# A graph layer's node pass on one core: flags turned and bias products made at the second tile, a group's last z formed ahead of the next group's first aggregate

## The diff under test

Four places move; no instruction is added or removed. On TensorE the transposes of the next group's flags come ahead of the `z` sum of the second tile instead of the third, and the four bias products of the next group come right behind the second tile's sums instead of ahead of the fourth's. On ScalarE the copy to `flagsT` comes behind the square of the first tile instead of behind the layer norm of the last. On VectorE the next group's first `aggregate` comes behind this group's last `combine` (and the split of the experts' weights) instead of ahead of it.

```diff
@@ ScalarE
             for tile in range(len(tiles)):
                 layernorm(i, tile)
-                if tile == len(tiles) - 1 and i + 1 < NG:
-                    transposed_flags(i + 1)
                 if tile > 0:
                     square(i, tile - 1)
                 elif i > 0:
                     square(i - 1, len(tiles_of(i - 1)) - 1)
+                if tile == 1 and i + 1 < NG:
+                    transposed_flags(i + 1)
             split_high(i)
@@ VectorE
                     degrees(i + 1)
                 if tile + 1 < len(tiles):
                     aggregate(i, tile + 1)
-                elif i + 1 < NG:
-                    aggregate(i + 1, 0)
                 combine(i, tile)
             split_low(i)
+            if i + 1 < NG:
+                aggregate(i + 1, 0)
@@ TensorE
             for tile in range(len(tiles)):
-                if i + 1 < NG and tile == 2:
+                if i + 1 < NG and tile == 1:
                     flag_transposes(i + 1)
-                if i + 1 < NG and tile == len(tiles) - 1:
-                    for ahead in range(len(tiles_of(i + 1))):
-                        bias(i + 1, ahead)
                 add_z(i, tile)
                 if on_pool(tile):
                     add_square(i, tile - 1)
+                if i + 1 < NG and tile == 1:
+                    for ahead in range(len(tiles_of(i + 1))):
+                        bias(i + 1, ahead)
```

## The program it belongs to

```python
h = x
xn = _batchnorm(x, norm1_g, norm1_b)
agg = jax.ops.segment_sum(xn[edge_index[0]], edge_index[1], num_segments=N)
deg = jax.ops.segment_sum(jnp.ones((E,), x.dtype), edge_index[1], num_segments=N)
agg = agg / jnp.maximum(deg, 1.0)[:, None]
conv_out = jax.nn.relu(agg @ W_conv + b_conv)
...
return _batchnorm(conv_out + h_attn + h, norm2_g, norm2_b)
...
x = x + _L0_gnn_ref(_layernorm(x, axis=-1), batch0, edge_index, ...)
x = x + _L0_ffn_ref(_layernorm(x, axis=-1)[None], ...)[0]
```

## Baseline

| what | before |
|---|---|
| median of three executions | 1371.19 us (1367.69 to 1371.64) |
| the profiled execution, its own time | 1369.85 us |
| its span | 1367.8 us |
| busy share of the span: PE, DVE, ACT, POOL | 88%, 66%, 48%, 46% |
| mean granted TensorE clock | 0.959 |
| `z` written by VectorE (L1408), first to last start | 512.3 to 711.9 us |
| highest rate in the span's 40 slices | 368 GB/s |

### Profiler output for the unedited kernel

The page is one execution under the profiler, slowest core; times in us unless marked ns, Lnnn a source line. Parts: engine busy times, 40 slices in busy tenths (PEclk is TensorE's granted clock), DMA queues, the critical chain, the costliest instruction groups (busy, mean ns, idle before and its releaser), DMA issues. The chain is left out here.

```text
span 1367.8 us, 16635 instructions
## 1 busy us (share of the span) xinstructions
PE 1208.4 (88%) x5315; PEld 832.0 (61%) x5315; DVE 905.5 (66%) x2393; ACT 650.7 (48%) x1050; POOL 635.1 (46%) x509
## 2 busy tenths in 40 slices
PE   5978799999899957677783799999999999999998
PEld 1312478777787821111112588888888888888886
DVE  7576677676677535667657777777766677777632
ACT  3364656565566505566551443444444444444441
POOL 5698457777677532233323343333344433333321
PEclk9999999999999978899995899999999999999999
DMA  9999488888787668999841222222233332222111
GB/s 347 368 331 319 134 216 156 142 147 145 144 157 138 87 139 252 340 333 330 288 148 62 92 90 96 93 93 93 93 113 106 130 113 92 92 92 86 53 57 47
DMA packets 116222, 217.24 MB, mean 159 GB/s; under 512 B 14649, under 2 KB 19797, under 8 KB 116144
## 3 DMA queue, kind: packets, MB, share of 16 engines
q1 hardware_dynamic: 98224, 173.72, 36.9%
q0 software_dynamic: 17920, 42.61, 17.4%
HBM read 133.69 MB, written 82.62 MB: 158 GB/s over the span
## 5 line engine op out<-in xcount | busy, mean ns | idle before, releaser
L1707 POOL TENSOR_TENSOR hid_low<-work,hid_high 128x512 fp32r<-128x512 f32 (+1 forms) x80 | 107.9, 1348 | 366.0 <-ACT hid_high L1758 366.0
L468 POOL DMA_INDIRECT gsum<-arena,scatter_at x80 | 130.5, 1632 | 85.4 <-issue 85.1
L2009 PE MATMUL bank<-y_high,w_in_high 128*128 128x512 f32 (+1 forms) x400 | 160.1, 400 | 1.4 <-DVE y_low L1858 1.4
L2050 PE MATMUL bank<-w_out_high,hid_high 128*128 128x512 f32 (+1 forms) x395 | 157.6, 399 | 0.7 <-issue 0.7
L2009 PE MATMUL bank<-y_low,w_in_high 128*128 128x512 f32 (+1 forms) x400 | 156.6, 392 | 0.0
L2009 PE MATMUL bank<-y_high,w_in_low 128*128 128x512 f32 (+1 forms) x400 | 156.6, 392 | 0.0
L1303 POOL TENSOR_TENSOR square_sum<-square_sum,z_square 128x512 f32<-128x512 f32 x39 | 59.8, 1534 | 147.6 <-ACT z_square L1335 147.6
L1008 PE MATMUL bank<-w_high,sum_high 128*128 128x512 f32 x320 | 125.8, 393 | 1.3 <-DVE w_low L826 1.3
L1008 PE MATMUL bank<-w_low,sum_high 128*128 128x512 f32 x320 | 125.9, 394 | 0.0
L1008 PE MATMUL bank<-w_high,sum_low 128*128 128x512 f32 x320 | 125.8, 393 | 0.0
L2050 PE MATMUL bank<-w_out_high,hid_low 128*128 128x512 f32 (+1 forms) x316 | 124.9, 395 | 0.0
(11 more groups left out here) (274 smaller groups left out, 2794.9 us busy)
## 6 DMA issues: line engine op xcount, KB each, us to landing
ring<-in_x SPq DMA_DIRECT2D x55, 1024.0 KB, 9.3
gsum<-zeros SPq DMA_DIRECT2D x20, 1056.0 KB, 13.6
sum_in<-gsum SPq DMA_DIRECT2D x19, 1056.0 KB, 7.8
out<-ring SPq DMA_DIRECT2D x19, 1024.0 KB, 4.3
ring<-zbuf SPq DMA_DIRECT2D x17, 1024.0 KB, 7.6
zbuf<-ring SPq DMA_DIRECT2D x15, 1024.0 KB, 5.4
dst_row<-in_dst SPq DMA_DIRECT2D x39, 128.0 KB, 4.2
zbuf<-z_late SPq DMA_DIRECT2D x2, 1024.0 KB, 11.7
```

Source lines behind the costliest of these rows:

```text
L468: nc.gpsimd.indirect_dma_start(gsum[:, :], bass.IndirectOffsetOnAxis(ap=scatter_at[:, j % 4, b:b + 1], axis=0), rows_out[:, j % 4, b, :], ...
L1707: nc.gpsimd.tensor_tensor(hid_low[:, s, c, 0:width], product[:, c % 2, 0:width], hid_high[:, s, c, 0:width], ALU.subtract).then_inc(hid_lo ...
L2009: last = nc.tensor.matmul(psum[:, 0:width], w[:, k, c * P:(c + 1) * P], m[:, s, k, 0:width], start=(k == 0 and m is y_high and w is w_in_h ...
L2050: last = nc.tensor.matmul(out_bank[tile % 2][0:n, :], m[:, s, k, at], w[:, k, :], start=(k == SH and m is hid_high), stop=(k == order[-1] ...
```

## Expected

The prediction saw no full engine in the node pass: VectorE goes in step with a loop through three engines, DMA second limit. 17 us from 19 groups less 2 to 3 for DMA: 1371 - 14.5, or 1357 us, range 1347 to 1368.

## Measured

The kernel now needs 1.8% less time.

| what | before | after |
|---|---|---|
| median, four executions each | 1370.76 us | 1346.16 us |
| ratio, with its 95% interval | | 0.9821 (0.9800 to 0.9842) |
| the profiled execution: its time, its span | 1369.85, 1367.8 us | 1343.55, 1341.6 us |
| node pass, from the first start of a `combine` (L1408) to the last | 512.3 to 711.9: 199.6 us | 509.5 to 685.3: 175.8 us |
| VectorE's wait for the products (L1395) | 63.9 us | 3.4 us |

The node pass is 23.8 us shorter, and what follows it takes as long as before: from the last combine's start to the end 655.9 and 656.3 us. The pass also starts 2.8 us earlier in this execution, in code that wasn't changed; over all kernels here it starts between 506.4 and 512.9 us.

What follows compares the result with a forecast made beforehand.

Steps and rivals of the forecast that it cites:

- The products come early enough, and the 2.74 us of waiting go: Node pass, VectorE: products made some 3 us earlier and last z ahead of the aggregate, so 2.74 us idle a group go.
- A group now takes 9.36 us and will take 8.45, 0.9 less: Node pass: chain counted from the first z to two aggregates and a combine, about 8.45 us a group; 17 us over 19 groups.
- The sum: Node pass group from the first z: degrees 1.6, transposes and copy until 3.5, last combine until 6.45, then 2.0: about 8.45 us.
- GpSimd's hold: VectorE's degrees instruction of 0.16 us took 1.24 us beside GpSimd's addition; the forecast had degrees done at about 1.6 us.
- ScalarE's early copy holds back the third layer norm: ScalarE: flags copied ahead of the third layer norm must wait for transposes, which wait for degrees; copy until 3.5 us.
- The DMA engines are the second limit, 2 to 3 us: Node pass transfers: 3.1 MB in 8.45 us ask for 367 GB/s, best slice had 368; 2 to 3 us taken off the gain.
- ScalarE's wait costs more than is won: Way to a slower kernel: third layer norm and combines held back beyond 2.74 us; 0.7 us more a group, 1384 us; slower 0.04.

## Review

### Why the direction was right and the size was wrong

**The main cause.** In the kernel before, a group of the node pass was as long as one loop: second combine, `z` sum, flags' transposes, copy, bias products (4.01 us), then VectorE's own instructions from the next group's first aggregate to its second combine (5.35 us, or 5.57 with a split of the experts' weights): 9.36 or 9.58 us. VectorE stood 63.9 us in front of the products. VectorE's order alone left the 4.01 us as they were (4.02 measured) and shortened a group by what it took out of VectorE's own part. The change cut this loop in both of its parts, and the pass fell from 199.6 to 175.8 us, the kernel by 24.6 us. Either part does most of it alone: with the products made early and VectorE's order as before the kernel took 1342.25 us, 0.9824 of the kernel before, with VectorE's order alone 0.9858, with both 0.9821. The gains don't add up, since both shorten the same wait, and behind it other limits are near.

**"The products come early enough, and the 2.74 us of waiting go": right.** The wait fell from 63.9 to 3.4 us. This was one group's figure, though: over the 20 waits the mean was 3.2 us, since five early and late groups waited 3.8 to 5.1 us. The two of them at the end of the pass gave back 2.8 and 2.6 us, more than any regular one; the other three gave back 1.7, 0.7 and 1.0 us.

**"A group now takes 9.36 us and will take 8.45, 0.9 less": the step that failed.** Measured were 8.05 us for a group without a split, 1.31 less, and mostly 8.38 us for one with a split, 1.20 less than its 9.58; over the 19 transitions, with the waits for loads in them, 23.8 / 19 = 1.25 us. The sum took one group without a split for all. And it put GpSimd's hold, 1.1 us, on the degrees, ahead of transposes, copy and third layer norm. Even in the kernel before only 5 of the 20 degrees instructions took 1.24 us, and the others 0.15 to 0.17; after the change all 20 took 0.15 to 0.17 us. So the copy was done about 2.3 us after the first combine and not 3.5, and the last combine at 5.5 us and not 6.45. The hold fell on the combines (1.17 and 1.01 us instead of 0.68 in a regular group), and together with a split it made what follows the last combine 2.9 us and not 2.0. That the 8.45 us lie close to the 8.38 us of a group with a split is luck: two errors of 0.9 us each cancel, and the sum meant a group without one. The hold still cost: with GpSimd's additions cut to one column the combines took 0.69 us and a group 7.9 us. The Trainium skill, SBUF — State Buffer, section Who interferes with whom, says that a VectorE instruction with two SBUF inputs contends with a GpSimd instruction that reads SBUF; the trace agrees: the combine, with both inputs in SBUF, ended 0.55 us after GpSimd's addition, while two aggregates, with one input in PSUM, took 1.39 us together beside it (611.71, the addition from 612.22), as elsewhere.

**"ScalarE's early copy holds back the third layer norm": right, and it is what was left over.** ScalarE waited 1.03 us a group for the transposes and VectorE 26.4 us in all for `h`, 0.80 and 0.53 us in a group. With the copy one place later, behind the third layer norm, the wait for `h` was 12.0 us and the group 7.89 us; the ratio of 0.9798 could not be told from the change's 0.9821, while the pass in its trace was 6.2 us shorter. That it is faster in time is thus not shown.

**"The DMA engines are the second limit, 2 to 3 us": of the right order, for a wrong reason.** The sum took 368 GB/s, the best rate of a slice of some 34 us in the kernel before, for a ceiling; in slices of 1.5 us the same trace has up to 410 GB/s. It also took a group's 3104 KB for 3.1 million bytes, where they are 3.18 million, which at 8.45 us asks for 376 GB/s and not 367. After the change the engines moved 393 GB/s from 600 to 640 us. VectorE's wait for sums rose from 8.3 to 13.0 us, in four waits of early groups, 9.3 us of it in the group that ends near 550 us, where the loads of the experts' weights are in the queue too. With a quarter of a group's bytes left out a group kept its 8.38 us at 285 GB/s, so the engines didn't pace it. At 7.9 us they seem to: two runs that shortened the group in different ways, one with the flags copied later and one with GpSimd's additions cut, both ended there, at 400 and 401 GB/s, with waits for sums in most groups. No run left bytes out at that length, so this is read from the traces and not tested.

**"ScalarE's wait costs more than is won": didn't come.** It took 1.3 us of VectorE's time in a group, against the 2.74 us of waiting that went. That the last `z`, its store and the next loads come earlier isn't the main cause of the gain either: with only that combine moved ahead of the aggregate, and the weights' splits left behind the aggregate, the ratio was 0.9915, and a group with a split lost 0.60 us, one combine. Earlier loads had little to give: in the kernel before VectorE waited 8.3 us for them in all, 7.7 of it once.

**The parts of the miss.** Forecast were 17 us from the groups less 2.5 for DMA, 14.5; measured were 24.6 us. The groups gave 23.8 with the DMA waits already in it. So the miss of 10.1 us is 6.8 us from the size of a group, 2.5 us from the deduction for DMA, and 0.8 us outside the pass, within the spread of the runs (1343.55 to 1347.12 us).

### What to carry to other kernels

When an engine waits once per group at the end of a chain that begins with its own work, write the group down as a loop of two parts, what the others take and what the waiting engine does in between, and price every instruction that a reordering takes out of either; an instruction that moves along with the named one counts as well, as the splits did here. Take the group's length and wait as a mean over all groups, and from each kind of group, not from one. Then look for what stands close behind: here a group of 8.38 us, shortened at ScalarE's queue or at GpSimd's additions, stopped in either case at 7.9 us, with the DMA engines at 400 GB/s.

### What the runs showed of the hardware

- The 16 DMA engines moved 398 to 401 GB/s over 40 us windows in three of the kernels, loads and stores between HBM and SBUF together, in transfers of about 1 MB, and two of these kernels had a group of 7.9 us and waited for their loads. The Trainium skill, DMA: Bandwidth & Descriptors, section Specifications, gives about 358 GB/s as the HBM limit per core, half of a stack's 716 GB/s. This program runs on one core, and its measured 401 GB/s is above that figure; for this pass the measurement decides. A DMA share of 0.99 at 331 GB/s, as from 600 to 640 us before the change, was not yet a limit.
- Where GpSimd's addition falls decides which VectorE instruction pays: a degrees instruction on 128x4 elements took 1.24 us in five groups of the kernel before and 0.16 us after, where the combine ahead of it took 1.0 to 1.6 us instead of 0.68. A combine that was already running when the addition began kept its length: this one of the kernel before took 0.69 us, and the addition began at 617.32.

```profile
617.15 0.69 DVE L1408 SCALAR_TENSOR_TENSOR ring<-sum_in,h 128x512 f32<-128x512 f32 x1
```
